# The high part of an expert's weights: a maximum of the tile with itself in place of a copy

## The chip, the cores and the metric

The kernel runs on one core of a Trainium2 chip. A core has TensorE (matrix products), VectorE and ScalarE (elementwise work), GpSimd (elementwise work too), SyncE (issues transfers) and 16 DMA engines. The metric is the device time of one execution in microseconds (us); less is better.

## The reference, cut to what matters

The reference is a stack of two layers over 2048 tokens of width 512. The change lies in the mixture of experts of the first layer. Its tokens are projected to 128 latent columns, and every one of 16 experts is computed for every token; the gate weight is zero where the expert wasn't picked:

```python
xl = x2 @ Wdown.T                                  # 2048 x 128
for e in range(16):
    ye = xl @ rw1[e].T * square(relu(xl @ rwg[e].T)) @ rw2[e].T
    acc = acc + w_dense[:, e:e + 1] * ye           # hidden width 256
out = shared + acc @ Wup.T
```

## The kernel before, in words

The program runs in stages, one after the other: `mix_stage`, `latent_moe_stage` (the one that is changed), then the query, attention and output stages and the mixture of experts of the second layer. Each stage has one instruction stream per engine, written out by hand, and semaphores between them.

**Numbers in two parts.** The products run in a reduced fp32 format (fp32r). To keep the precision, every operand is written as a high part (the value rounded to fp32r) and a low part (the value less its high part), and `product` (lines 57 to 61) makes three matmuls of each product: high by high, high by low, low by high.

**The experts' loop.** The 2048 tokens are four groups of 512 (`NG`), the hidden width 256 is two blocks of 128, so that an expert is 8 half-steps (`HALVES`). For one half-step:

- TensorE fills a gate bank and an up bank (three matmuls each, lines 59 to 61) and adds a half-step that lies four back into the accumulators (line 876, three matmuls).
- ScalarE takes relu of the gate bank (line 786), squares it (line 791), and writes the high part of an earlier hidden tile (line 779).
- VectorE multiplies the up bank with the squared relu (line 829, `prod`), and subtracts for the low part of the hidden tile of two half-steps back (line 820, `lo`): two SBUF tiles of 128x512 in, one out.
- GpSimd multiplies `prod` with the gate weights (line 762, `hid`), two SBUF tiles of 128x512 as well.

The banks, `relu`, `prod` are double buffered by half-steps: TensorE refills a bank when VectorE's line 829 of two half-steps back is done (`prod_ready`, line 863).

**The split of the next expert's weights.** An expert's raw weights are one tile of 128x768 in fp32; SyncE loads two experts ahead into two halves of `expert_raw` (line 733). `split_weights` (lines 811 to 816), on VectorE, writes the high part (line 814, a copy with conversion to fp32r) and the low part (line 816, raw less high). It runs once ahead of the loop, for expert 0, and then once for each expert but the last, in the fifth half-step of that expert, behind the half-step's lines 829 and 820: 16 times in all. What follows it on VectorE is line 829 of the next half-step. TensorE waits for the low part (`w_lo`) before the first half-step of an expert (line 883).

Of the kernel before, what the change touches and what calls it, by code (L numbers as in the profile page):

```python
# [22 lines left out]
ALU = mybir.AluOpType  # L23
# [40 lines left out]
def whole(ap):  # L64

    return ap.bitcast(F32)


class Memory:
# [5 lines left out]
    def sb(self, name, shape, dtype=F32):  # L75
        return self.ctx.enter_context(self.nc.sbuf_tensor(name, shape, dtype))
# [7 lines left out]
    def sem(self, name):  # L84
        self.sems.append(self.ctx.enter_context(self.nc.semaphore(name)))
        return self.sems[-1]


def wait_count(eng, sem, count):

    if not isinstance(count, int) or count > 0:
        eng.wait_ge(sem, count)
# [11 lines left out]
def starts(n):  # L104

    return isinstance(n, int) and n == 0
# [585 lines left out]
def latent_moe_stage(nc, kept, io):  # L692
# [9 lines left out]
    with ExitStack() as ctx:  # L702
# [3 lines left out]
        raw = sb("expert_raw", [P, 2, C_ALL])  # L706
        wp = [mem.pair(f"expert_w{i}", [P, C_ALL]) for i in range(2)]
# [17 lines left out]
        w_hi, w_lo = sem("expert_w_hi"), sem("expert_w_lo")  # L725
# [12 lines left out]
        @block.sync  # L738
        def _(sp):
            load(sp, 0, 0)  # L740
            load(sp, 0, 1)
            with sp.Fori(1, E0 // 2) as pair:
                e = 2 * pair
                for i in range(2):
                    wait_alone(sp, w_lo, e + i - 1, kept.passed)
                    wait_alone(sp, hid_ready, (e + i - 1) * HALVES, kept.passed)
                    load(sp, e, i)
# [55 lines left out]
        @block.vector  # L803
        def _(dve):
            def latent_lo(g):
                part = slice(g * GW, (g + 1) * GW)
                dve.wait_ge(lat_hi, g + 1)
                dve.tensor_tensor(latp[1][:, part], kept.latent[:, part], whole(latp[0][:, part]),
                                  ALU.subtract).then_inc(lat_lo, 1)

            def split_weights(e, i):

                dve.wait_ge(w_loaded[i], (e - i) * 8 + 16)
                dve.tensor_copy(wp[i][0][:, :], raw[:, i]).then_inc(w_hi, 1)
                dve.wait_ge(w_hi, e + 1)
                dve.tensor_tensor(wp[i][1][:, :], raw[:, i], whole(wp[i][0][:, :]), ALU.subtract).then_inc(w_lo, 1)

            def lo(n, m):
                dve.wait_ge(hid_hi, n + 1)
                dve.tensor_tensor(hidp[1][:, m % 4], hid[:, m % 4], whole(hidp[0][:, m % 4]),  # L820
                                  ALU.subtract).then_inc(hid_lo, 1)

            def pair_of_experts(e, last=False):
                for m in range(2 * HALVES):
                    n = e * HALVES + m
                    dve.wait_ge(relu2_ready, n + 1)
                    dve.wait_ge(up_filled, n + 1)
                    wait_count(dve, hid_ready, n - 1)
                    dve.tensor_tensor(prod[:, m % 2], up_bank[m % 2][:, :], relu2[:, m % 2],  # L829
                                      ALU.mult).then_inc(prod_ready, 1)  # L830
                    if m >= SPLIT_LAG or not starts(e):
                        lo(n - SPLIT_LAG, m - SPLIT_LAG)
                    if m % HALVES == DOWN_LAG and not (last and m > HALVES):

                        i = m // HALVES
                        wait_count(dve, down_done, (e + i) * HALVES)
                        split_weights(e + i + 1, (i + 1) % 2)

            latent_lo(0)
            split_weights(0, 0)  # L840
            for g in range(1, NG):
                latent_lo(g)
            pair_of_experts(0)
            with dve.Fori(1, E0 // 2 - 1) as pair:
                e = 2 * pair
                pair_of_experts(e)
            pair_of_experts(E0 - 2, last=True)
            for m in range(2 * HALVES - SPLIT_LAG, 2 * HALVES):
                lo((E0 - 2) * HALVES + m, m)
# [1362 lines left out]
```

## Time and profile before

| | us |
|---|---|
| three runs | 1200.56, 1204.70, 1206.06 |
| median | 1204.70 |
| the profiled execution | 1203.85 |
| its span, first to last instruction | 1202.1 |
| stage of the change, about | 244 to 534 of the span |

How to read it: the page gives the share of the span in which each engine was busy; the timelines give single instructions with start and duration, and in brackets the idle time just before one and what ended it. PE is TensorE, PEld its weight loads, DVE VectorE, ACT ScalarE, POOL GpSimd, SP SyncE. A profile is one execution and has a time of its own, so sums made from it are compared with 1203.85 us.

### The profile page before, as it was taken

How to read it: one execution, taken by the hardware profiler on the slowest of the kernel's cores; microseconds unless marked ns; L12 is line 12 of the kernel's file. 1: busy time of each engine (PE TensorE's matmuls, PEld its weight loads, DVE VectorE, ACT ScalarE, POOL GpSimd, SP SyncE). 2: the span in 40 equal slices, each digit the busy share in tenths (PEclk: the TensorE clock that was granted, in tenths of full speed). 3: DMA queues.
4: the chain of work that ended last, by engine and by line, in shares of the span. 5: the costliest groups of instructions: out<-in, count | busy, mean ns of one | idle time of the engine just before them, and what ended most of it. 6: DMA issues, size and time to landing. Idle time of an engine off the chain costs nothing. (4 is left out here: it accounts for less than half of the span.)

```text
span 1202.1 us, 14554 instructions
## 1 busy us (share of the span) xinstructions
PE 943.6 (78%) x4164; PEld 733.5 (61%) x4165; DVE 721.4 (60%) x1219; ACT 480.5 (40%) x869; POOL 387.2 (32%) x321
## 2 busy tenths in 40 slices
PE   1256867889999999966896986957999699999910
PEld 1245655667777777754775775845777466776700
DVE  5878888367777777756434766957248233333335
ACT  3434514257777777762334544423232011111100
POOL 4422100047877777753000003023000122222155
PEclk9968868889999999986997997977999899999965
DMA  6110000022211221211001101032000696344368
GB/s 220 53 35 35 1 1 1 5 97 97 97 69 75 96 96 49 95 35 61 1 0 62 70 1 35 1 106 105 1 1 1 244 387 230 126 127 131 109 188 257
DMA packets 37255, 102.16 MB, mean 85 GB/s; under 512 B 5136, under 2 KB 6160, under 8 KB 34640
## 3 DMA queue, kind: packets, MB, share of 16 engines
q1 hardware_dynamic: 21152, 64.63, 14.6%
q0 software_dynamic: 6320, 20.71, 6.1%
q10 hardware_dynamic: 9744, 16.34, 3.8%
q8 instruction: 20, 0.33, 0.1%
q14 instruction: 19, 0.16, 0.0%
HBM read 80.82 MB, written 20.84 MB: 85 GB/s over the span
## 5 line engine op out<-in xcount | busy, mean ns | idle before, releaser
L762 POOL TENSOR_TENSOR expert_hid<-expert_prod,expert_gates 128x512 f32<-128x512 f32 x128 | 212.5, 1665 | 72.8 <-DVE expert_prod L829 71.7
L829 DVE TENSOR_TENSOR expert_prod<-up,expert_relu 128x512 f32<-128x512 f32 x128 | 88.3, 690 | 70.9 <-ACT expert_relu L791 70.9
L1963 POOL DMA_INDIRECT slot_rows<-xn_scratch,slot_token x47 | 44.5, 947 | 252.3 <-PE turn L2056 144.5
L2020 DVE COPY slot_y<-y 128x512 f32<-128x512 f32 x47 | 32.5, 692 | 132.1 <-PE y L2078 132.1
L786 ACT ACTIVATE expert_relu<-gate 128x512 f32<-128x512 f32 x128 | 76.8, 600 | 68.5 <-PE gate L61 68.5
L820 DVE TENSOR_TENSOR expert_hidp_lo<-expert_hid,expert_hidp_hi 128x512 fp32r<-128x512 f32 x128 | 96.1, 751 | 0.1
L2070 PE MATMUL up<-w_rt_up,slot_xt 128*128 x376 | 90.2, 383 | 0.0
L2078 PE MATMUL y<-w_rt_down,slot_mid_t 128*128 x188 | 88.4, 593 | 0.6 <-ACT slot_mid_t L1988 0.6
L779 ACT ACTIVATE expert_hidp_hi<-expert_hid 128x512 fp32r<-128x512 f32 x128 | 80.0, 625 | 4.0 <-POOL expert_hid L762 1.9
L791 ACT ACTIVATE expert_relu<-expert_relu 128x512 f32<-128x512 f32 x128 | 79.5, 621 | 0.1
L2070 PEld LDWEIGHTS up<-w_rt_up,slot_xt 128*128 128x128 f32 x376 | 68.8, 193 | 7.7
L590 PE MATMUL turn<-ident,xn 128*128 128x128 f32 x128 | 26.1, 369 | 53.9 <-ACT xn L329 25.0
L59 PE MATMUL gate<-latent_p_hi,expert_w_hi 128*128 128x512 f32 x128 | 52.4, 409 | 15.3 <-DVE expert_prod L829 12.4
L590 PEld LDWEIGHTS turn<-ident,xn 128*128 128x128 f32 x128 | 21.1, 192 | 57.3 <-issue 41.0
L1985 ACT ACTIVATE slot_mid<-up 128x256 f32<-128x256 f32 x47 | 18.1, 384 | 91.2 <-PE up L2070 91.2
L1988 ACT ACTIVATE slot_mid_t<-mid 128x256 f32<-128x256 f32 x47 | 18.1, 384 | 90.8 <-PE mid L2063 90.8
L270 POOL TENSOR_SCALAR vareps<-meanvar 128x4 f32<-128x4 f32 x8 | 7.6, 947 | 141.1 <-DVE meanvar L423 141.1
L876 PE MATMUL acc<-expert_hidp_hi,expert_w_hi 128*128 128x512 f32 x128 | 50.4, 394 | 1.7 <-DVE expert_hidp_lo L820 1.7
L2078 PEld LDWEIGHTS y<-w_rt_down,slot_mid_t 128*128 128x128 f32 x188 | 35.6, 190 | 25.7 <-issue 23.3
L59 PE MATMUL up<-latent_p_hi,expert_w_hi 128*128 128x512 f32 x128 | 50.4, 394 | 0.0
L61 PE MATMUL up<-latent_p_hi,expert_w_lo 128*128 128x512 f32 x128 | 50.4, 394 | 0.0
L61 PE MATMUL gate<-latent_p_hi,expert_w_lo 128*128 128x512 f32 x128 | 50.4, 393 | 0.0
(324 smaller groups left out, 2504.8 us busy)
## 6 DMA issues: line engine op xcount, KB each, us to landing
expert_gates<-gate_scratch SPq DMA_DIRECT2D x16, 1024.0 KB, 5.4
y_scratch<-slot_y ACTq DMA_DIRECT2D x47, 256.0 KB, 2.0
w_rt_up<-in_wrt_up SPq DMA_DIRECT2D x16, 512.0 KB, 5.4
w_rt_down<-in_wrt_down SPq DMA_DIRECT2D x16, 512.0 KB, 7.4
expert_raw<-in_experts SPq DMA_DIRECT2D x16, 384.0 KB, 3.1
x_rows<-in_x SPq DMA_DIRECT2D x4, 1024.0 KB, 5.4
ctx_t<-in_ctx_t SPq DMA_DIRECT2D x4, 1024.0 KB, 5.0
ctx_raw<-in_ctx_t SPq DMA_DIRECT2D x4, 1024.0 KB, 4.8
```

Source lines behind the costliest of these rows:

```text
L59: pe.matmul(out, w[0], x[0], start=first, stop=False)
L61: return pe.matmul(out, w[1], x[0], start=False, stop=last)
L590: done = pe.transpose(turn_bank[i % 2][:, c * P:(c + 1) * P], xn[which][:, i, c * P:(c + 1) * P], kept.ident[:, :])
L762: pool.tensor_tensor(hid[:, m % 4], prod[:, m % 2], gates[:, i, g * GW:(g + 1) * GW], ALU.mult).then_inc(hid_ready, 1)
L779: act.activation(hidp[0][:, m % 4], hid[:, m % 4], ACT.Copy).then_inc(hid_hi, 1)
L786: act.activation(relu[:, m % 2], gate_bank[m % 2][:, :], ACT.Relu).then_inc(relu_done, 1)
L791: act.activation(relu2[:, m % 2], relu[:, m % 2], ACT.Square).then_inc(relu2_ready, 1)
L820: dve.tensor_tensor(hidp[1][:, m % 4], hid[:, m % 4], whole(hidp[0][:, m % 4]), ALU.subtract).then_inc(hid_lo, 1)
L829: dve.tensor_tensor(prod[:, m % 2], up_bank[m % 2][:, :], relu2[:, m % 2], ALU.mult).then_inc(prod_ready, 1)
L876: done = pe.matmul(acc[g][:, :], w[a][:, :], h[b], start=False, stop=False, skip_group_check=True)
L2070: done = pe.matmul(up_bank[i][:, 0:HID], xt[i][:, k], w_up[:, bass.ds(e, 1), k * HID:(k + 1) * HID] .rearrange("p o m -> p (o m)"), start= ...
L2078: done = pe.matmul(y_bank[i][:, :], mid_t[i][:, j], w_down[:, bass.ds(e, 1), j * D:(j + 1) * D] .rearrange("p o m -> p (o m)"), start=(j = ...
```

## The change

Line 814, one instruction: the copy from the raw weights to the high part becomes an elementwise maximum whose two inputs are both the raw weights. The maximum of a value with itself is the value, so that the same number is written. Output, conversion, semaphore and place in the stream stay as they are.

```diff
             def split_weights(e, i):
 
                 dve.wait_ge(w_loaded[i], (e - i) * 8 + 16)
-                dve.tensor_copy(wp[i][0][:, :], raw[:, i]).then_inc(w_hi, 1)
+                dve.tensor_tensor(wp[i][0][:, :], raw[:, i], raw[:, i], ALU.max).then_inc(w_hi, 1)
                 dve.wait_ge(w_hi, e + 1)
                 dve.tensor_tensor(wp[i][1][:, :], raw[:, i], whole(wp[i][0][:, :]), ALU.subtract).then_inc(w_lo, 1)
```

## Rows read from the trace of the kernel before

**Rows 1.** Page, part 1, then the longest pieces of the chain that ended last

```profile
PE 943.6 (78%) x4164; PEld 733.5 (61%) x4165; DVE 721.4 (60%) x1219; ACT 480.5 (40%) x869; POOL 387.2 (32%) x321
...
942.88 7.98 DMA slot_rows<-xn_scratch,slot_token
```

**Rows 2.** Windows, one expert from split to split

```profile
core 0: us, PE busy (x) PEld busy (x) DVE busy (x) ACT busy (x) POOL busy (x), PEclk, DMA share, GB/s
279.33:296.73 17.40, 16.62 (x74) 13.44 (x73) 13.18 (x20) 13.21 (x25) 13.20 (x9) 1.00 0.22 83
```

**Rows 3.** Waits, 245 to 535 us: total us, times, longest us

```profile
PEld gate L59 <- DVE expert_prod L829: 18.2, 15, 1.4
PE gate L59 <- DVE expert_prod L829: 12.4, 16, 0.9
```

**Rows 4.** Lines 814 (from 261 us on) and 816: duration ns min/median/max, starts

```profile
L814 DVE CAST expert_w_hi<-expert_raw x15: 1655/1656/1656, 261.9 to 505.5; 128x768 fp32r<-128x768 f32 x15
...
L816 DVE TENSOR_TENSOR expert_w_lo<-expert_raw,expert_w_hi x16: 957/957/959, 248.0 to 507.2; 128x768 fp32r<-128x768 f32 x16
```

**Rows 5.** Timeline of VectorE, second split in the loop: start us, us, line, tiles

```profile
278.73 0.68 DVE L820 TENSOR_TENSOR expert_hidp_lo<-expert_hid,expert_hidp_hi 128x512 fp32r<-128x512 f32 x1
279.33 1.66 DVE L814 CAST expert_w_hi<-expert_raw 128x768 fp32r<-128x768 f32 x1
281.02 0.96 DVE L816 TENSOR_TENSOR expert_w_lo<-expert_raw,expert_w_hi 128x768 fp32r<-128x768 f32 x1
281.89 0.68 DVE L829 TENSOR_TENSOR expert_prod<-up,expert_relu 128x512 f32<-128x512 f32 x1
...
283.69 1.19 DVE L820 TENSOR_TENSOR expert_hidp_lo<-expert_hid,expert_hidp_hi 128x512 fp32r<-128x512 f32 x1
```

**Rows 6.** Timeline of GpSimd, the same split

```profile
278.89 1.68 POOL L762 TENSOR_TENSOR expert_hid<-expert_prod,expert_gates 128x512 f32<-128x512 f32 x1 [0.36 <-DVE expert_prod L829]
...
282.66 1.68 POOL L762 TENSOR_TENSOR expert_hid<-expert_prod,expert_gates 128x512 f32<-128x512 f32 x1 [2.09 <-DVE expert_prod L829]
```

**Rows 7.** Timeline of TensorE, the same split

```profile
277.61 0.39 PE L59 MATMUL gate<-latent_p_hi,expert_w_hi 128*128 128x512 f32 x1
...
279.65 0.39 PE L59 MATMUL gate<-latent_p_hi,expert_w_hi 128*128 128x512 f32 x1
...
281.46 0.39 PE L876 MATMUL acc<-expert_hidp_hi,expert_w_lo 128*128 128x512 f32 x1
282.63 0.50 PE L59 MATMUL gate<-latent_p_hi,expert_w_hi 128*128 128x512 f32 x1 [0.78 <-DVE expert_prod L829]
```

**Rows 8.** Timeline, the first split, ahead of the loop

```profile
247.38 0.56 DVE L814 CAST expert_w_hi<-expert_raw 128x768 fp32r<-128x768 f32 x1 [1.61 <-DMA expert_raw<-in_experts]
...
248.99 0.80 PE L59 MATMUL gate<-latent_p_hi,expert_w_hi 128*128 128x512 f32 x1 [2.97 <-DVE expert_w_lo L816]
```

**Rows 9.** Line 820 (duration ns min/median/max), then the timeline near the stage's end

```profile
L820 DVE TENSOR_TENSOR expert_hidp_lo<-expert_hid,expert_hidp_hi x128: 680/682/1775, 257.7 to 531.0; 128x512 fp32r<-128x512 f32 x128
...
528.45 3.21 DVE L820 TENSOR_TENSOR expert_hidp_lo<-expert_hid,expert_hidp_hi 128x512 fp32r<-128x512 f32 x3
...
528.61 1.66 POOL L762 TENSOR_TENSOR expert_hid<-expert_prod,expert_gates 128x512 f32<-128x512 f32 x1 [0.36 <-DVE expert_prod L829]
529.05 1.77 DVE L820 TENSOR_TENSOR expert_hidp_lo<-expert_hid,expert_hidp_hi 128x512 fp32r<-128x512 f32 x1
```

**Rows 10.** Lines of VectorE by form: busy us, mean ns, idle before

```profile
L1305 DVE SCALAR_TENSOR_TENSOR attp_lo<-att,attp_hi 128x256 fp32r<-128x256 f32 x4 | 1.7, 426 | 0.1
L1300 DVE SCALAR_TENSOR_TENSOR att<-scores 128x256 f32<-128x256 f32 x4 | 1.7, 425 | 0.1
```

**Rows 11.** Timeline of SyncE, then DMA issues of the page: KB, us to landing

```profile
270.82 0.35 SPq L733 DMA_DIRECT2D expert_raw<-in_experts  x1
...
expert_raw<-in_experts SPq DMA_DIRECT2D x16, 384.0 KB, 3.1
```

## The prediction

> **What bounds the kernel now.** The page comes first: TensorE is the busiest engine, and the chain that ended last can be followed back only to about 943 us [rows 1]. It begins behind the stage that is changed, which runs from about 244 to 534 us, so that stage has to be read from its own waits.
>
> The windows come next. One expert is one period, from one weight split to the next: 17.40 us, of which TensorE is busy 16.62 us and VectorE, ScalarE and GpSimd about 13.2 us each, at a granted clock of 1.00 [rows 2]. TensorE is thus the bound, and what it leaves idle is 17.40 - 16.62 = 0.78 us in each expert. The reader should ask who causes these 0.78 us. The waits say it: TensorE's first gate product after the split waits for VectorE's product of line 829, and its weight load did so 15 times, 18.2 us in all [rows 3]. Fifteen is the number of splits inside the loop (16 experts, the first split before it).
>
> The timelines show how. Undisturbed, TensorE's half-steps follow each other at 279.65 - 277.61 = 2.04 us [rows 7]. Eight make 16.32 us, and the period is 1.08 us longer: that is the split's whole price now. VectorE runs the copy of line 814 and the subtraction of line 816 ahead of the next line 829; when that one is done, at 281.89 + 0.68 = 282.57 us, TensorE starts again at 282.63 us [rows 5, 7]. In the split, VectorE is the path.
>
> **The copy's duration is mostly a wait.** The 15 copies in the loop take 1.656 us [rows 4], and the first one, when GpSimd has no work, 0.56 us [rows 8]. In the loop the copy starts at 279.33 us, while GpSimd's product of line 762 runs from 278.89 to 280.57 us; the copy ends at 280.99 us, 0.42 us after GpSimd's end [rows 5, 6]. So it stands still beside GpSimd's instruction and moves its data afterwards. The tempting reading is that a two-input instruction does not do this, for the 16 subtractions of line 816 all take 0.957 us [rows 4]. But line 816 runs from 281.02 to 281.98 us, when GpSimd is idle; its next product starts at 282.66 us [rows 5, 6]. Those rows say nothing about the question.
>
> Line 820 does. It subtracts two SBUF tiles of 512 columns, usually in 0.682 us, at most in 1.775 us [rows 9]. At 283.69 us it starts while GpSimd is at work until 284.34 us, takes 1.19 us and ends 0.54 us after GpSimd [rows 5, 6]. The nearest case is at 529.05 us. There, as at the copy, the instruction ahead on VectorE is a line 820 (three follow each other from 528.45 us), and GpSimd's product started 0.44 us earlier; the second line 820 takes 1.77 us and ends 0.55 us after GpSimd's end at 530.27 us [rows 9]. Two-input instructions therefore wait for GpSimd exactly as the copy does, and a line 820 just ahead doesn't let the next one through first.
>
> **The change, part by part.** Removed are 16 copies, added 16 maxima of the same 768 columns on the same engine, in the same place, with the same wait and semaphore. No DMA and no wait is added or moved.
>
> *The first split.* It has no GpSimd instruction beside it. A two-input instruction of 768 columns takes 0.957 us by line 816 [rows 4] against 0.56 us: +0.40 us. It is on the path, for TensorE's first product waits for the line 816 behind it [rows 8].
>
> *The other 15.* The maximum starts at the same point and should wait for the same GpSimd end, then move 768 columns. Line 820's tail behind GpSimd is 0.55 us for 512 columns [rows 9]. Each further column costs (957 - 682) / 256 = 1.07 ns [rows 4, 9], so 768 columns need 0.55 + 256 x 1.07 ns = 0.82 us. The copy's tail is 0.42 us. That is +0.40 us for each, 2.06 us in place of 1.656 us, and 15 x 0.40 = 6.0 us.
>
> *Bounds.* Where a maximum doesn't wait it takes 0.957 us, 0.70 us less than now. Where none of its fixed part overlaps the wait it takes (280.57 - 279.33) + 0.957 = 2.20 us, 0.54 us more. With the first split's +0.40 us, the ends are 0.40 - 15 x 0.70 = -10.1 us and 0.40 + 15 x 0.54 = +8.5 us. I take 2.06 us, since the case at 529.05 us agrees in everything but the width.
>
> *Reading the same tile twice* has a row too: the maximum of line 1300 takes `scores` on both inputs and needs 425 ns for 256 columns, like line 1305 with two different tiles, 426 ns [rows 10]. No extra price.
>
> *What is late next.* Behind the maximum on VectorE stand line 816 and line 829; for line 829 wait TensorE (the bank to refill) and GpSimd (its next product). TensorE's gap grows from 0.78 to 1.18 us. GpSimd idles through the gap already, 2.09 us [rows 6]. Everything after restarts from that line 829, so the delay is passed on whole. The next expert's raw weights are not late: their load is issued at 270.82 us, lands 3.1 us later and is needed at 279.33 us [rows 5, 11], so 5.4 us are spare.
>
> **Sum.** 15 x 0.40 + 0.40 = +6.4 us. The profiled execution took 1203.85 us around a span of 1202.1 us, so it would take 1210.3 us. It lies 0.85 us under the median of 1204.7 us; on the median the forecast is **1211.1 us**, +0.53%.
>
> **Rivals.** *First, faster: the maximum doesn't wait for GpSimd.* The place is the second input. If the engine fetches one tile once for both inputs, GpSimd is not in its way; the rows at 283.69 and 529.05 us had two different tiles, and line 1300 shows no collision either way. It decides at the first split in the loop, near 262 us. Price: 15 x (1.656 - 0.957) - 0.40 = 10.1 us. All of it would be real, since 0.70 us is less than the 1.08 us that a split costs: 1194.6 us. Against it: line 1300 is no faster than line 1305, as one would expect if both inputs are read. Chance 0.10. The Trainium skill, page "SBUF — State Buffer", section "Who interferes with whom", states a condition that fits this: outside the modes that use two ports, a VectorE instruction with at most one SBUF input doesn't contend with GpSimd, and one with two does. Whether one tile given twice counts as one input or two, it doesn't say. Counted as one, the time would be that of this rival; counted as two, the forecast. The trace agrees with the half on two inputs by line 820's 1.77 us.
>
> *Second, no change.* Either the maximum becomes a plain copy on its way to the chip, or TensorE's gap is not set by VectorE, so that only the first 0.40 us remain: 1204.7 to 1205.1 us. Against it: both engine timelines and the waits name line 829 at all 15 gaps [rows 3, 5, 7]. Chance 0.04.
>
> *Forecast case*, the maximum waits and the delay is passed on: 0.86.
>
> **How the numbers follow.** About 0.5%, here 6.0 us, is what a measurement of this kernel can tell from no change. The forecast of +6.4 us lies just above it. The three runs before lie 5.5 us apart, so a median can miss by a microsecond or two; the upper bound of the tail, up to +8.5 us, tips the balance to the slow side. I split the 0.86 into 0.49 slower and 0.37 within. With the rivals: faster 0.10, same 0.37 + 0.04 = 0.41, slower 0.49. The range goes from 1205.0 us, which takes in the 0.40 us alone, to 1215.5 us, the upper bound of 1213.2 us and some scatter. It leaves out the faster rival and a small tail.
>
> **What would show it.** Line 814 should stand in the new profile with 15 instructions near 2.06 us and one of 0.957 us, each of the 15 ending about 0.82 us after a GpSimd product that began before it. Line 816 should stay at 0.957 us, the split-to-split period become 17.80 us, and TensorE's gap before its first gate product 1.18 us. The prediction is wrong if line 814 takes about 0.957 us throughout (first rival), if it grows and the period doesn't, or if the period changes by another amount than line 814 does.

## The result, and the profile after

Eleven runs each, side by side: 1204.70 us before and 1209.93 us after, by medians, 5.23 us more. The ratio is 1.0042, 95% interval 1.0026 to 1.0058. The whole interval lies above 1, so the kernel became slower. The ratio itself stays below the 0.5% that the prediction took as its line; the interval reaches to both sides of that line. The profiled execution after took 1208.26 us, with a span of 1206.5 us.

The changed line and the subtraction behind it, as durations min/median/max in ns with the first and last start, answer to [rows 4]:

```profile
L814 DVE TENSOR_TENSOR expert_w_hi<-expert_raw x16: 957/2053/2056, 245.1 to 509.2; 128x768 fp32r<-128x768 f32 x16
...
L816 DVE TENSOR_TENSOR expert_w_lo<-expert_raw,expert_w_hi x16: 957/958/959, 246.1 to 511.2; 128x768 fp32r<-128x768 f32 x16
```

One maximum, the first, takes 0.957 us, the others 2.05 us; line 816 is what it was. Here is the second split in the loop on VectorE, as [rows 5]:

```profile
277.10 0.68 DVE L820 TENSOR_TENSOR expert_hidp_lo<-expert_hid,expert_hidp_hi 128x512 fp32r<-128x512 f32 x1
...
277.70 2.05 DVE L814 TENSOR_TENSOR expert_w_hi<-expert_raw 128x768 fp32r<-128x768 f32 x1
279.78 0.96 DVE L816 TENSOR_TENSOR expert_w_lo<-expert_raw,expert_w_hi 128x768 fp32r<-128x768 f32 x1
280.66 0.68 DVE L829 TENSOR_TENSOR expert_prod<-up,expert_relu 128x512 f32<-128x512 f32 x1
```

GpSimd beside it, as [rows 6]:

```profile
277.26 1.67 POOL L762 TENSOR_TENSOR expert_hid<-expert_prod,expert_gates 128x512 f32<-128x512 f32 x1 [0.36 <-DVE expert_prod L829]
281.42 1.68 POOL L762 TENSOR_TENSOR expert_hid<-expert_prod,expert_gates 128x512 f32<-128x512 f32 x1 [2.49 <-DVE expert_prod L829]
```

GpSimd's product ends at 277.26 + 1.67 = 278.93 us, the maximum at 279.75 us, 0.82 us later. The copy of before ended 0.42 us behind it. TensorE's gap after the split, as the last two rows of [rows 7], and the waits of the stage, as [rows 3]:

```profile
279.83 0.39 PE L876 MATMUL acc<-expert_hidp_hi,expert_w_lo 128*128 128x512 f32 x1
281.40 0.50 PE L59 MATMUL gate<-latent_p_hi,expert_w_hi 128*128 128x512 f32 x1 [1.18 <-DVE expert_prod L829]
```

```profile
PEld gate L59 <- DVE expert_prod L829: 24.1, 15, 1.8
PE gate L59 <- DVE expert_prod L829: 18.3, 16, 1.3
```

The gap grew from 0.78 to 1.18 us, and TensorE's wait for line 829 from 12.4 to 18.3 us over the stage: 5.9 us, which is 15 x 0.39. The windows give the same from split to split, 17.40 us before [rows 2]:

```profile
277.70:295.49 17.79, 16.61 (x74) 13.44 (x73) 13.56 (x19) 13.22 (x25) 13.19 (x9) 1.00 0.22 81
```

TensorE is as busy as before (16.61 and 16.62 us); all of the 0.39 us is idle time. Ahead of the loop, as [rows 8]:

```profile
245.13 0.96 DVE L814 TENSOR_TENSOR expert_w_hi<-expert_raw 128x768 fp32r<-128x768 f32 x1 [1.48 <-DMA expert_raw<-in_experts]
...
247.14 0.80 PE L59 MATMUL gate<-latent_p_hi,expert_w_hi 128*128 128x512 f32 x1 [3.24 <-DVE expert_w_lo L816]
```

From the split's start to TensorE's start it was 248.99 - 247.38 = 1.61 us and is 2.01 us now: the first 0.40 us are on the path too.

**Where the 4.4 us between the two spans come from.** The first split begins 2.25 us earlier after (245.13 against 247.38 us), before any changed instruction has run. From the first split to the last it is 509.16 - 245.13 = 264.03 us in place of 505.53 - 247.38 = 258.15 us: +5.9 us, against 15 x 0.40 = 6.0 us. From the last split to the reading of the accumulators it is 27.59 us in place of 28.07 us, though this stretch holds one more 0.40 us. These are the windows of that stretch, of the kernel before and of the changed one:

```profile
505.53:533.60 28.07, 25.54 (x105) 19.50 (x103) 19.51 (x27) 18.55 (x34) 19.70 (x12) 0.96 0.00 0
```

```profile
509.16:536.75 27.59, 24.66 (x105) 18.90 (x103) 19.90 (x27) 18.56 (x34) 19.70 (x12) 1.00 0.00 0
```

The granted clock (third number from the end) had a mean of 0.96 before and 1.00 after: in that execution before, the last matmuls ran at the lower of the two levels, 0.63 us each, and after at the higher, 0.40 us. I take that for a difference between executions; no run was made on it. The stages behind make up the rest, 4.4 + 2.25 - 5.9 + 0.5 = 1.2 us. Why the stages ahead and behind shifted by one or two microseconds is not shown; the eleven runs of the kernel before spread from 1200.56 to 1207.63 us, so shifts of that size also occur without a change.

### The profile page after: what moved, and what is told of

The parts are those of the page before. It is cut to its first block and busy times, and to the rows that moved or that the text cites. A ratio compares the mean times of both kernels' runs of the same rounds, so it can differ in the third digit from the quotient of the medians.

```text
span 1206.5 us, 14554 instructions
## 1 busy us (share of the span) xinstructions
PE 943.1 (78%) x4164; PEld 732.9 (61%) x4165; DVE 727.6 (60%) x1219; ACT 480.7 (40%) x869; POOL 385.9 (32%) x321
## 5 line engine op out<-in xcount | busy, mean ns | idle before, releaser
L59 PE MATMUL gate<-latent_p_hi,expert_w_hi 128*128 128x512 f32 x128 | 52.2, 408 | 21.5 <-DVE expert_prod L829 18.3
L60 PE MATMUL gate<-latent_p_lo,expert_w_hi 128*128 128x512 f32 x128 | 50.4, 394 | 0.0
L60 PE MATMUL up<-latent_p_lo,expert_w_hi 128*128 128x512 f32 x128 | 50.3, 393 | 0.0
```

The lines of the kernel that those rows point to most:

```text
L59: pe.matmul(out, w[0], x[0], start=first, stop=False)
L60: pe.matmul(out, w[0], x[1], start=False, stop=False)
```

## Experiments

The theory is that of the prediction: a VectorE instruction with two SBUF inputs (inputs in the core's on-chip buffer), and the copy, stand still until GpSimd's running product ends, and then need the time of their own columns. The rivals were that only the shape of an input matters (one tile given twice is one input), that every VectorE instruction is slowed beside GpSimd, or that the maximum's extra time is a longer wait.

**A second tile in place of the same tile twice** (e3_two_tiles). One tile is set to a very small number ahead of the first split, so the maximum is still the raw weight.

```diff
-                dve.tensor_copy(wp[i][0][:, :], raw[:, i]).then_inc(w_hi, 1)
+                dve.tensor_tensor(wp[i][0][:, :], raw[:, i], floor[:, :], ALU.max).then_inc(w_hi, 1)
```

Expected:

> The maximum of the raw weights with a second tile that holds a very small number in place of the raw weights twice. Theory (one tile on both inputs counts as two inputs): 2.05 us in the loop and 0.957 us for the first, period 17.80 us, time within 3 us of the changed kernel, about 1210 us. Rival (the same tile twice is fetched once, or twice with a collision): the two-tile form takes another time than 2.05 us in the loop, or than 0.957 us alone.

Measured: 1209.98 us in one run (the kernel before beside it 1206.37 us). The line's 16 instructions (it is line 816 in this kernel):

```profile
L816 DVE TENSOR_TENSOR expert_w_hi<-expert_raw,expert_floor x16: 959/2055/2055, 245.6 to 509.3; 128x768 fp32r<-128x768 f32 x16
```

2.055 us in the loop, 0.959 us alone: the same as with one tile twice. One tile on both inputs counts as two inputs, neither cheaper nor dearer. The Trainium skill's page "SBUF — State Buffer", section "Who interferes with whom", states that a VectorE instruction with two SBUF inputs contends with a GpSimd instruction that reads SBUF; the 2.05 us of both forms agree.

**GpSimd's product cut short** (e2_copy_short_pool and e2_max_short_pool). GpSimd multiplies 8 columns of 512; the gate weights are left out of the others, which hold zero. The second kernel has the changed line 814 as well.

```diff
-                    pool.tensor_tensor(hid[:, m % 4], prod[:, m % 2], gates[:, i, g * GW:(g + 1) * GW],
+                    pool.tensor_tensor(hid[:, m % 4, 0:8], prod[:, m % 2, 0:8], gates[:, i, g * GW:g * GW + 8],
```

Expected:

> The copy as before, and GpSimd's product of line 762 cut from 512 to 8 columns (the gate weights are left out of the other columns). Theory: with nothing to queue behind, the 15 copies of the loop fall from 1.656 to 0.56 us; the next product of VectorE then comes about 0.65 us later than without a split, which TensorE's slack of 1.73 - 1.08 = 0.65 us just covers, so the period is 16.3 to 16.4 us and the time about 15 x 1.05 = 16 us below before, some 1189 us. Rival (the copy's 1.656 us is not GpSimd's doing): it stays near 1.656 us and the period near 17.4 us.

> The maximum as in the changed kernel, with GpSimd's product cut to 8 columns. Theory (copy and maximum queue alike, and only their rates differ): the maxima take 0.957 us, 0.40 us more than the copy without GpSimd, just as they take 0.40 us more with it; the period is about 0.4 us above that of the copy without GpSimd, 16.7 to 16.8 us, and the time about 1195 us. Rival (the maximum's extra is a longer wait behind GpSimd): without GpSimd copy and maximum have the same period.

Measured, one run each: 1187.41 us with the copy, 1188.46 us with the maximum. The 15 splits in the loop, of the copy and of the maximum (line 815 here):

```profile
L815 DVE CAST expert_w_hi<-expert_raw x15: 555/560/561, 260.0 to 488.9; 128x768 fp32r<-128x768 f32 x15
```

```profile
L815 DVE TENSOR_TENSOR expert_w_hi<-expert_raw x15: 955/961/961, 257.4 to 491.2; 128x768 fp32r<-128x768 f32 x15
```

GpSimd's short product is over soon after the split begins. Here are one split of the copy and one of the maximum, each with the product beside it:

```profile
275.97 0.58 POOL L763 TENSOR_TENSOR expert_hid<-expert_prod,expert_gates 128x8 f32<-128x8 f32 x1 [1.46 <-DVE expert_prod L830]
276.41 0.56 DVE L815 CAST expert_w_hi<-expert_raw 128x768 fp32r<-128x768 f32 x1
```

```profile
273.63 0.58 POOL L763 TENSOR_TENSOR expert_hid<-expert_prod,expert_gates 128x8 f32<-128x8 f32 x1 [1.46 <-DVE expert_prod L830]
274.07 0.95 DVE L815 TENSOR_TENSOR expert_w_hi<-expert_raw 128x768 fp32r<-128x768 f32 x1
```

GpSimd ends 0.14 us after either instruction has started, and the two end 0.42 and 0.81 us behind it, as they did behind the long product. They take 0.560 and 0.961 us, 0.40 us apart as beside the long product. So the wait is common to both, and what the change adds is the difference of their undisturbed times. From first to last start the period is (488.9 - 260.0) / 14 = 16.35 us and (491.2 - 257.4) / 14 = 16.70 us: the copy costs TensorE 0.03 us over its 16.32 us, the maximum 0.38 us. The periods are as expected; the time of the maximum's run is not, 1188.46 us against about 1195 us. The two single runs lie only 1.05 us apart, though their 14 periods from the first split in the loop to the last differ by 233.8 - 228.9 = 4.9 us: in the maximum's run the stretch ahead of that split is 2.6 us shorter (257.4 against 260.0 us), and the stretch behind the last split 1.3 us. Why is not shown; one run each can't tell it from the spread between executions.

**The split ahead of line 820** (e4_split_first), with the copy. VectorE's instruction then comes first and GpSimd's second.

```diff
-                    if m >= SPLIT_LAG or not starts(e):
-                        lo(n - SPLIT_LAG, m - SPLIT_LAG)
                     if m % HALVES == DOWN_LAG and not (last and m > HALVES):
...
                         split_weights(e + i + 1, (i + 1) % 2)
+                    if m >= SPLIT_LAG or not starts(e):
+                        lo(n - SPLIT_LAG, m - SPLIT_LAG)
```

Expected:

> The copy as before, but the split stands ahead of line 820 in its half-step, so that the copy starts about 0.16 us before GpSimd's product. Theory (the instruction that comes first holds GpSimd up, and the next one queues in its place): the copy takes 0.56 us, GpSimd's product moves its data after it, and the subtraction of line 816 queues behind that one and takes about 1.95 us in place of 0.957; the period stays near 17.3 to 17.4 us and the time within 3 us of before. Rival (the copy is slowed by GpSimd's activity whatever the order): the copy stays at 1.656 us or takes longer, and line 816 stays at 0.957 us.

Measured: 1202.63 us in one run (before beside it 1205.79 us). Lines 814 and 816, and the timeline of a split with GpSimd's product in between:

```profile
L814 DVE CAST expert_w_hi<-expert_raw x16: 549/553/561, 243.9 to 500.8; 128x768 fp32r<-128x768 f32 x16
...
L816 DVE TENSOR_TENSOR expert_w_lo<-expert_raw,expert_w_hi x16: 959/1934/1934, 244.5 to 501.4; 128x768 fp32r<-128x768 f32 x16
```

```profile
275.10 0.55 DVE L814 CAST expert_w_hi<-expert_raw 128x768 fp32r<-128x768 f32 x1
...
275.26 1.54 POOL L762 TENSOR_TENSOR expert_hid<-expert_prod,expert_gates 128x512 f32<-128x512 f32 x1 [0.36 <-DVE expert_prod L829]
...
275.69 1.93 DVE L816 TENSOR_TENSOR expert_w_lo<-expert_raw,expert_w_hi 128x768 fp32r<-128x768 f32 x1
```

The copy now runs in 0.55 us with GpSimd's product starting inside it, and the 0.957 us subtraction takes 1.93 us: it ends at 277.62 us, 0.82 us behind GpSimd's end at 276.80 us. The wait moved from one instruction to the next, and the period stayed: (500.8 - 257.8) / 14 = 17.36 us. The single time, 3.16 us below the median of before, is just outside the 3 us that were expected, and one run doesn't show whether that is a gain. TensorE's wait moved too, from the gate product to the accumulators, which need line 820:

```profile
278.28 0.50 PE L876 MATMUL acc<-expert_hidp_hi,expert_w_hi 128*128 128x512 f32 x1 [0.73 <-DVE expert_hidp_lo L820]
```

So a copy that starts ahead of GpSimd's product doesn't wait, and the instruction behind it waits in its place. That the copy in turn holds GpSimd up, as the expectation had it, is not shown: GpSimd's row is 1.54 us long, no longer than the usual 1.68 us.

**One input** (e1_one_input). The high part is the maximum over an axis of length one, a reduction that changes no value. It has one SBUF input and, as its duration shows, moves about as many columns per microsecond as the two-input maximum.

```diff
-                dve.tensor_copy(wp[i][0][:, :], raw[:, i]).then_inc(w_hi, 1)
+                dve.tensor_reduce(wp[i][0][:, :], raw[:, i].unsqueeze(2), AX_X, ALU.max).then_inc(w_hi, 1)
```

Expected:

> Line 814 becomes a maximum over an axis of length one (a reduction): one SBUF input, 768 columns, at one column per cycle. Theory (the second input is what queues behind GpSimd): all 16 take about 0.96 us as the undisturbed subtraction does, though GpSimd's product is running; the subtraction behind it then starts about 0.25 us before GpSimd ends and takes about 1.07 us instead of 0.957; the period from split to split falls from 17.40 to about 16.8 us, and the time to 1204.7 + 0.4 - 15 x 0.59 = about 1196 us. Rival (every VectorE instruction that writes or reads SBUF queues behind GpSimd): 2.05 us each as the maximum, period 17.80 us, about 1210 us.

Measured: 1194.23 us against 1206.37 us, ratio 0.9916, interval 0.9892 to 0.9941. Lines 814 and 816, then the second split in the loop on GpSimd, VectorE and TensorE:

```profile
L814 DVE TENSOR_REDUCE expert_w_hi<-expert_raw x16: 945/945/954, 245.6 to 495.4; 128x768 fp32r<-128x768 f32 x16
...
L816 DVE TENSOR_TENSOR expert_w_lo<-expert_raw,expert_w_hi x16: 958/1076/1077, 246.6 to 496.4; 128x768 fp32r<-128x768 f32 x16
```

```profile
276.53 1.68 POOL L762 TENSOR_TENSOR expert_hid<-expert_prod,expert_gates 128x512 f32<-128x512 f32 x1 [0.36 <-DVE expert_prod L829]
...
276.96 0.95 DVE L814 TENSOR_REDUCE expert_w_hi<-expert_raw 128x768 fp32r<-128x768 f32 x1
277.94 1.08 DVE L816 TENSOR_TENSOR expert_w_lo<-expert_raw,expert_w_hi 128x768 fp32r<-128x768 f32 x1
278.94 0.68 DVE L829 TENSOR_TENSOR expert_prod<-up,expert_relu 128x512 f32<-128x512 f32 x1
...
279.68 0.50 PE L59 MATMUL gate<-latent_p_hi,expert_w_hi 128*128 128x512 f32 x1 [0.19 <-DVE expert_prod L829]
```

The reduction starts at the point where the copy and the maximum stood still, runs through in 0.95 us beside GpSimd's product, and only line 816 meets the product's last 0.27 us (it ends at 278.21 us), which makes it 1.08 us. TensorE's gap falls to 0.19 us; the period, in the windows:

```profile
272.30:289.10 16.80, 16.61 (x73) 13.44 (x72) 12.57 (x20) 13.21 (x25) 13.29 (x8) 1.00 0.24 95
```

16.80 us, 0.60 us less than with the copy. Over 15 periods with the first split's +0.39 us that makes about 8.6 us; the medians lie 12.1 us apart, and the interval, 0.59% to 1.08% (7.1 to 13.0 us), holds both. An instruction that is slower by itself (0.95 against 0.56 us) makes the kernel faster than both versions. The Trainium skill's page "SBUF — State Buffer", section "Who interferes with whom", states that a VectorE instruction with one SBUF input, outside the two-port modes, doesn't contend with GpSimd; the 0.945 us agree. The copy has one input as well, and it does wait, so in these runs the number of inputs alone doesn't tell who waits. The reduction differs from the maximum in its kind as well as in its inputs; no run varies one without the other.

**The low part in three pieces** (e5_pieces), the attempt to remove what is left. High part by reductions; the low part in pieces of 256 columns in the half-steps 1, 3 and 5, behind line 820.

```diff
+                    if m % HALVES in (1, 3, 5) and not (last and m > HALVES):
...
+                        split_piece(e + i + 1, (i + 1) % 2, m % HALVES // 2)
```

Expected:

> The one-input form for the high part, and the low part cut into three pieces of 256 columns in the half-steps 1, 3 and 5 of the expert, each behind line 820 (the first split stays whole, and the load of the raw weights no longer waits for the gate weights' buffer). Theory (a two-input piece queues to GpSimd's end and then needs its columns): each piece ends 0.29 us after GpSimd's end, which puts VectorE's next product 0.62 us late, just inside TensorE's slack of 0.65 us; TensorE's gap of 0.78 us nearly goes, the period falls to 16.4 us, and the time is 15 x 1.0 = 15 us below before, about 1190 us. Rival (three waits behind GpSimd cost more than one, since a late half-step doesn't catch up before the next piece): the period is above the 16.80 us of the one-input form in one piece, and the time above 1194 us.

Measured: 1193.40 us against 1205.79 us, ratio 0.9893, interval 0.9869 to 0.9917. Against the one-input form in one piece (0.9892 to 0.9941) the intervals overlap: no gain that could be told apart. The window of one expert, and two pieces of one expert with GpSimd between:

```profile
282.30:299.18 16.88, 16.88 (x73) 13.28 (x72) 15.56 (x22) 13.52 (x25) 13.33 (x9) 1.00 0.23 85
```

```profile
291.19 0.81 DVE L827 TENSOR_TENSOR expert_w_lo<-expert_raw,expert_w_hi 128x256 fp32r<-128x256 f32 x1
...
294.84 1.51 DVE L827 TENSOR_TENSOR expert_w_lo<-expert_raw,expert_w_hi 128x256 fp32r<-128x256 f32 x1
```

```profile
292.77 3.30 POOL L763 TENSOR_TENSOR expert_hid<-expert_prod,expert_gates 128x512 f32<-128x512 f32 x2 [1.05 <-DVE expert_prod L842]
```

The expected 16.4 us were wrong: the period is 16.88 us in this window and 16.84 us on the mean of 14 (the third piece's reduction starts at 265.42 us first and at 501.11 us last), and the rival holds on this point. Its time, above 1194 us, isn't told apart from the measured 1193.40 us. Each piece ends behind GpSimd as assumed (296.35 us, 0.28 us after GpSimd's 296.07 us). But the late half-step makes GpSimd run two products back to back, 3.30 us without a pause, and the next piece waits for the second of them: 1.51 us. The product of line 842 behind that piece is late, and TensorE's gate product starts when it ends (296.28 + 0.68 = 296.96 us):

```profile
296.28 0.68 DVE L842 TENSOR_TENSOR expert_prod<-up,expert_relu 128x512 f32<-128x512 f32 x1
...
297.01 0.50 PE L59 MATMUL gate<-latent_p_hi,expert_w_hi 128*128 128x512 f32 x1
```

In place of one wait of TensorE for each split there are now two shorter ones. These are its weight loads' waits for that product over the stage, with the low part in one piece and in three:

```profile
PEld gate L59 <- DVE expert_prod L829: 9.3, 15, 0.8
```

```profile
PEld gate L59 <- DVE expert_prod L842: 10.1, 29, 0.4
```

They are too short to show as idle time in the window, where TensorE's rows overlap and fill all 16.88 us, but their sum is no smaller. A wait doesn't shrink with its instruction, and a step that is made late brings GpSimd's next product into the way.

## Why the prediction was right

**The bound.** VectorE's path through the split sets TensorE's gap: right. The gap took over the whole of the added time, 0.78 to 1.18 us as forecast, and in the run with one input it followed down to 0.19 us.

**The price of one maximum.** Forecast 2.06 us, measured 2.053; forecast tail behind GpSimd 0.82 us, measured 0.82. The row at 529.05 us [rows 9] was the right neighbour; line 816's 16 equal rows [rows 4], which seemed to speak for a free pass, were indeed taken when GpSimd was idle. As soon as line 816 met GpSimd's product, it took 1.08 us or 1.93 us.

**The first split.** Forecast +0.40 us on the path, measured 2.01 - 1.61 = 0.40 us.

**The sum.** From the first split to the last +5.9 us, against 6.0 us by the sum. The whole kernel shows 5.23 us by medians and not 6.4; the interval, 0.26% to 0.58% (3.1 to 7.0 us), holds both. The forecast of 1211.1 us is 1.2 us above the measured median. So close a match of the whole kernel is in part luck, since the stretches outside the loop shifted by up to 2.25 us between the two profiled executions; the test of the sum is the period, 17.79 us against 17.80 us.

**The chances.** The likeliest single outcome, slower by over 0.5%, didn't come: the ratio is 1.0042, on the other side of a line that the text put 0.4 us below the forecast. The prediction treated this as nearly even, 0.49 to 0.41. What tipped it to the slow side, the upper bound of the tail (+0.54 us for each), had no row behind it: the two rows of line 820 already gave a tail of 0.54 and 0.55 us for 512 columns.

**The rivals.** The first one fell by the result itself, 2.05 us for line 814 in the loop, and the run with two tiles gives the same price: one tile twice waits like two. Its price was mis-sized as well. It put 0.70 us on each split, but when the high part passes freely, line 816 comes early enough to meet the same GpSimd product; the run with one input, in which just that happens, gained 0.60 us. The lower bound of the prediction, -10.1 us, rests on the same 0.70 us and lies too low for the same reason. The second rival fell by the timelines: line 814 and the gap moved by the same 0.40 us.

## What to carry to other kernels

Where an elementwise instruction takes longer than its columns need, look at what the neighbouring engine runs beside it before replacing it: here 1.1 of the copy's 1.656 us were a wait for GpSimd's running product, and a two-input instruction in its place waited just as long. Choose the instruction by what it takes while the neighbour works, not by its time alone: a copy of 0.56 us lost to a reduction of 0.95 us. And before counting on a freed wait, ask which instruction stands next in the line for it.

## What was not expected of the hardware

A reduction over an axis of length one writes 768 columns to fp32r in 0.945 us with or without GpSimd's product beside it (0.954 us ahead of the loop, 0.945 to 0.948 us in it), where the copy takes 0.56 or 1.656 us and the two-input maximum 0.957 or 2.053 us. And the fixed part of a waiting instruction, the part that doesn't grow with its columns, overlaps its wait in the cases shown here: the tail behind GpSimd's end was 0.81 to 0.82 us for 768 columns in three different instructions (the maximum, line 816 behind the copy, line 816 behind the reduction), and 0.28 us for 256, while a whole instruction of 768 columns takes 0.957 us.
